# Linear attention's units reordered: the output's transposes and division one unit later, the output copied ahead of the exponentials

### What does this kernel compute?

```python
h = _layernorm(x) * (1 + ca) + sa
x = x + ga * attn(h)                 # then the second half of the block

def attn(x):                         # 16 heads of 8, 64 features a head
    q, k, v = split(x @ Wqkv + bqkv)
    qf, kf = _features(q), _features(k)          # exp(clip(proj * sqrt_2s - s, -20, 20)) * weights
    # causal, with a running state (the sums go on from chunk to chunk):
    kv_cur = cumsum(kf[..., :, None] * v[..., None, :]) + kv_state
    k_cur = cumsum(kf) + k_state
    ctx = einsum('bhtf,bhtfd->bhtd', qf, kv_cur)
    den = maximum(einsum('bhtf,bhtf->bht', qf, k_cur), 1e-06)
    return (ctx / den[..., None]).reshape(B, T, C) @ Wout + bout
```

### Which lines change?

TensorE now transposes a unit's output after the next-but-one unit's key-query products have been issued, that is, one turn of its loop later, and the transposes of a finished batch's attention come behind the feature products. VectorE divides a unit's output at the start of the next turn, ahead of the mask, and clips the first part of the features always behind the mask. ScalarE copies keys and output ahead of both exponentials in every unit; before, one of the two exponentials came ahead of them in the second and fourth unit of a set, and ahead of the output's copy in the others. No instruction is added or dropped.

```diff
@@ ScalarE
             for n in range(AUNITS):
                 s, b, j, t = unit_of(n)
                 clips = clipped_in(n)
-                if t % 2 == 1:
-                    for f, c in clips[:1]:
-                        feature_exp(f, c)
                 if turned_in(n) is not None:
                     save_att(turned_in(n))
                 if n + 1 < AUNITS:
                     save_kT(n + 1)
                 if norm_at(n, N_TURN) is not None:
                     save_xn(norm_at(n, N_TURN), bank[4])
-                if t % 2 == 0:
-                    for f, c in clips[:1]:
-                        feature_exp(f, c)
                 save_o(n)
-                for f, c in clips[1:]:
+                for f, c in clips:
                     feature_exp(f, c)
@@ TensorE
                 i = turned_in(n)
                 if n + 1 < AUNITS:
                     products(n + 1)
-                if i is not None:
-                    turn_att(i)
+                if n:
+                    turn_o(n - 1)
                 if t == 0 and s + 1 < SETS:
                     features(2 * (s + 1) + 1)
                 if t == 2 and s + 2 < SETS:
                     features(2 * (s + 2))
+                if i is not None:
+                    turn_att(i)
                 if n + 1 < AUNITS:
                     turn_k(n + 1)
...
                 values(n)
                 new_state(n)
-                turn_o(n)
                 if i is not None:
                     project(i)
+            turn_o(AUNITS - 1)
             turn_att(NB - 1)
@@ VectorE
             for n in range(AUNITS):
                 t = n % TB
                 clips = clipped_in(n)
-                if t % 2 == 1:
-                    for f, c in clips[:1]:
-                        clip_above(f, c)
+                if n:
+                    divide(n - 1)
                 if n + 1 < AUNITS:
                     mask(n + 1)
-                if t % 2 == 0:
-                    for f, c in clips[:1]:
-                        clip_above(f, c)
+                for f, c in clips[:1]:
+                    clip_above(f, c)
                 add_state(n)
                 for f, c in clips[1:]:
                     clip_above(f, c)
-                divide(n)
                 if turned_in(n) is not None:
                     residual(turned_in(n))
                 for first, work_on in ((N_STATS, statistics), (N_FIRST, norm_first), (N_SECOND, norm_second), (N_SCALE, norm_scale)):
                     if norm_at(n, first) is not None:
                         work_on(norm_at(n, first))
+            divide(AUNITS - 1)
             residual(NB - 1)
```

### What did one profiled run look like?

How to read it: one execution, slowest core, us unless ns; L and a number is a source line. 1 busy time by engine, 2 the same in 40 slices (tenths; PEclk the granted TensorE clock), 3 DMA queues, 4 the chain that set the end, 5 groups by cost and what they waited for, 6 DMA issues and landing times.

```text
span 1490.4 us, 31287 instructions
## 1 busy us (share of the span) xinstructions
PE 1206.6 (81%) x10362; PEld 841.5 (56%) x10362; DVE 1082.5 (73%) x2986; ACT 862.5 (58%) x2115; POOL 909.2 (61%) x722
## 2 busy tenths in 40 slices
PE   4884988878887499999999999999999984478840
PEld 2343656555555266666666666666666653366740
DVE  7763777777776588887988889888888875243435
ACT  3343445554554378887787877878777783132310
POOL 0225866677772465655577585766857665477773
PEclk8675999999999599999999999999999997698985
DMA  9999970000001122322223232332233221576737
GB/s 330 409 410 408 386 97 2 2 2 2 2 4 42 31 73 68 85 75 71 72 78 82 75 90 67 89 81 74 81 81 84 72 67 46 156 234 198 212 112 232
DMA packets 143915, 178.14 MB, mean 120 GB/s; under 512 B 23569, under 2 KB 106033, under 8 KB 143633
## 3 DMA queue, kind: packets, MB, share of 16 engines
q1 hardware_dynamic: 127728, 153.37, 33.8%
q0 software_dynamic: 7104, 14.66, 2.8%
q10 hardware_dynamic: 8928, 8.16, 1.9%
HBM read 58.98 MB, written 87.78 MB: 98 GB/s over the span
## 4 chain that ended last, share of the span: by engine, by line
PE 40%; DVE 21%; POOL 14%; issue 13%; ACT 7%; DMA 3%; SPq 1%; DVEq 0%; POOLq 0%; ACTq 0%
PE bank L947 29%; POOL y_rows L639 6%; PE pt_banks L1195 5%; PE pt_banks L947 3%; DVE slab_q L1651 2%; DVE work L1522 2%; POOL x_rows L630 1%; DVE sq_qkn L1534 1%; POOL k_hl L582 1%; DVE q_hl L1642 1%; DVE slab_q L1637 1%; POOL x_rows L596 1%; PE bank L1016 1%; PE bank L1075 1%; ACT angles L736 1%
## 5 line engine op out<-in xcount | busy, mean ns | idle before, releaser
L576 POOL TENSOR_TENSOR slab_k<-slab_q 128x512 f32<-128x512 f32 x128 | 210.8, 1666 | 198.5 <-DVE slab_q L1637 198.4
L1651 DVE CUSTOM_DVE_ANT_0 slab_q<-bank,const 128x128 f32<-128x128 f32 (+2 forms) x384 | 181.5, 509 | 86.9 <-PE bank L947 84.6
L808 ACT ACTIVATE slab_v<-pt_banks 128x256 f32<-128x256 f32 (+3 forms) x256 | 180.1, 703 | 109.0 <-PE pt_banks L1195 104.3
L803 ACT ACTIVATE slab_q<-slab_q,low 128x128 f32<-128x128 f32 (+2 forms) x384 | 219.1, 574 | 10.1 <-DVE low L1651 9.8
L1637 DVE TENSOR_TENSOR slab_q<-slab_k,rope 128x1024 f32<-128x1024 f32 x128 | 161.3, 1261 | 3.6 <-DMA slab_k<-slab_k 3.4
L542 POOL TENSOR_SCALAR work<-work,small 128x512 f32<-128x512 f32 x64 | 129.4, 2022 | 52.0 <-ACT work L730 49.2
L947 PE MATMUL bank<-slab_v,mod_store 128*64 128x512 f32 (+3 forms) x1024 | 152.0, 439 | 9.8 <-issue 9.8
L947 PE MATMUL bank<-k_hl,q_hl 64*128 64x256 f32 (+2 forms) x1152 | 153.3, 371 | 7.9 <-POOL k_hl L582 6.7
L1195 PE MATMUL pt_banks<-const,slab_q 128*128 128x128 f32 x1024 | 152.0, 281 | 4.7 <-ACT slab_v L808 4.7
L639 POOL DMA_INDIRECT y_rows<-slab_v,slab_q x126 | 122.6, 973 | 52.1 <-issue 37.5
L1195 PEld LDWEIGHTS pt_banks<-const,slab_q 128*128 128x128 f32 x1024 | 110.8, 141 | 43.4 <-issue 23.8
(11 more groups left out here) (300 smaller groups left out, 2658.1 us busy)
## 6 DMA issues: line engine op xcount, KB each, us to landing
x_rows<-slab_x SPq DMA_DIRECT2D x5, 13000.0 KB, 80.5
slab_k<-slab_k SPq DMA_DIRECT2D x512, 64.0 KB, 2.1
mod_store<-inv_rows SPq DMA_DIRECT2D x128, 128.0 KB
w_in<-w_rows SPq DMA_DIRECT2D x64, 128.5 KB
slab_q<-x_rows SPq DMA_DIRECT2D x126, 65.0 KB
w_in<-w_rows ACTq DMA_DIRECT2D x62, 128.5 KB
w_rows<-in_w SPq DMA_DIRECT2D x2, 2048.0 KB, 53.0
picks<-y_rows SPq DMA_DIRECT2D x4, 768.0 KB, 4.7
```

Of the source, the lines that this page charges most:

```text
L576: nc.gpsimd.tensor_tensor((q_rot, k_rot)[which][:, u % 2, :], part[:, 2 * which, :], part[:, 2 * which + 1, :], ALU.add).then_inc((q_ready ...
L803: nc.scalar.activation(pr, pr, ACT.Exp, bias=low[:, t, h:h + 1], scale=-1.0, accum_out=rsum[:, u % 2, t, h:h + 1]).then_inc(p_exp, 1)
L808: nc.scalar.activation(pt[:, :, 0:t + 1, t * P:(t + 1) * P], pt_banks[:, :, 0:(t + 1) * P].rearrange("p h (k q) -> p h k q", q=P), ACT.Cop ...
L1651: v.tensor_tensor_reduce(out=prob[t][:, h, :], in0=bank[3 + h][:, score_cols(t)], in1=mask_b[:, SEQ - n:SEQ], scale=1.0, scalar=3e38, op0= ...
```

### How fast was the old version?

| what | value |
| --- | --- |
| time, median of 3 runs | 1487.86 us (1487.08 to 1491.67) |
| profiled execution: time, span | 1492.2 us, 1490.4 us |
| mean granted TensorE clock | 0.908 |
| TensorE matmul busy | 1206.6 us (81%) |
| TensorE weight loads busy | 841.5 us (56%) |
| VectorE busy | 1082.5 us (73%) |
| ScalarE busy | 862.5 us (58%) |
| GpSimd busy | 909.2 us (61%) |

### What happened to the run time?

Run time went down by 1.1%.

The changed kernel takes 1472.65 us (median of 4 runs, 1469.9 to 1479.76) against 1489.76 us before (1487.08 to 1498.77): a ratio of 0.9892, 95% interval 0.9854 to 0.993. That is 17 us faster, inside the stated range, and 11 us less gain than forecast.

The account below looks back on a forecast made before the run. It took hand-offs between engines, not a full engine, to bound the 64 linear attention units (333 us). Saving 44 us and losing 16 gave 28 us off 1487.86: 1460 us, between 1440 and 1484.

Parts of the forecast that it names:

- Counting both copy waits as gone: TensorE in linear attention: output transposes' 31.8 us wait and state products' 12.1 us wait both vanish, 44 us saved.
- Crediting the moved transposes with it: Linear attention units: transposes placed behind the next key-query products (1.16 us) let those products cover the output's copy (0.37 us).
- gave 16 us back: VectorE reaches the division after the second clip and sometimes normalisation: about 2 us lost in each of 8 batches.
- The piece that it meant: A piece of normalisation on VectorE, such as the 1.58 us one, ahead of the division in some units.
- What the prediction put at nothing: Other divisions (0.65 us) before the next values: feature products cover half the units, key transposes mostly the others.
- the named reason: Divisions late behind VectorE's second clip and, in some units, normalisation pieces; the forecast's source of the 16 us loss.
- the rival outcome, 1507 us: Values wait for whole divisions (21 us) and normalisation pieces (42 us): 63 us added against 44 saved; slower had chance 0.10.

### Why was the prediction right in direction and too large in size?

**The main cause.** The change is faster because ScalarE copies the output and the keys before it turns to exponentials. That part alone makes the kernel 31 us faster (1459.64 us, 0.9785 of before), and TensorE's matmuls then wait 12.6 us for the two copies, where they waited 43.9. The rest of the change takes 13 us of it back: the later transposes and division. With copies first and the clips in the new order the kernel takes 1459.91 us; with the late transposes and division added, and the attention's transposes behind the feature products, which is the whole change, 1472.65 us. (Taken from each kernel's ratio to before, the loss is 9 to 16 us.)

**What the copies waited for.** The kernel before shows it in one unit:

```profile
300.11 0.66 PE L1016 MATMUL bank<-const,kf 128*128 128x128 f32 x4
...
301.27 0.65 PE L947 MATMUL bank<-sq_qkn,v_one 128*32 128x128 f32 x16
...
301.74 0.72 ACT L730 ACTIVATE work<-work,small 128x512 f32<-128x512 f32 x1 [1.61 <-DVE work L1522]
302.37 0.58 ACT L736 ACTIVATE angles<-bank 128x512 f32<-128x512 f32 x1
...
303.00 0.64 PE L947 MATMUL bank<-v_one,angles 128*64 128x9 f32 x16 [1.08 <-ACT angles L736]
```

The keys' transposes end at 300.77, but ScalarE sits for 1.61 us in front of an exponential whose clip VectorE has not made, and copies the keys (`angles`) only at 302.37. TensorE then stands idle for 1.08 us before the state products, and the output's copy and transposes come behind them. The Trainium skill has the rule behind this ("TensorE: Matmul & The Clock Gate", section "Architectural detail: the array is 16× 32×32, not 1× 128×128"): ScalarE and VectorE take their instructions strictly in order. The trace agrees: the copy starts 1.6 us after the end of the transposes that it reads, behind the exponential.

**Counting both copy waits as gone was right.** The prediction took 31.8 us of waiting for the output's copy and 12.1 us for the keys' copy as saved, 44 us. In the changed kernel 0.5 us of the first is left and the matmuls no longer wait for the second; a third wait, for a piece of normalisation ahead of transposes, fell from 5.2 to 0.7 us. Together 48 us went.

**Crediting the moved transposes with it was the misjudged step.** The prediction held that the next products cover the copy once the transposes stand behind them. They do, but the same products had covered the division before. The order with copies first and the transposes in their old place shows it at the same point of a batch:

```profile
292.25 0.64 PE L941 MATMUL bank<-v_one,angles 128*64 128x9 f32 x16
292.38 0.38 ACT L743 ACTIVATE spare<-bank 128x256 f32<-128x256 f32 x1 [0.58 <-PE bank L941]
...
295.44 0.65 PE L941 MATMUL bank<-sq_qkn,v_one 128*32 128x128 f32 x16
296.15 0.38 ACT L743 ACTIVATE spare<-bank 128x256 f32<-128x256 f32 x1 [0.58 <-PE bank L941]
...
296.58 0.44 PE L1069 MATMUL bank<-const,spare 128*128 128x128 f32 x2 [0.51 <-ACT spare L743]
296.95 1.16 PE L941 MATMUL pt_banks<-work,kf 64*128 64x128 f32 x16
297.06 0.17 DVE L1549 TENSOR_SCALAR den<-bank 128x8 f32<-128x8 f32 x1
...
297.50 0.22 DVE L1551 TENSOR_TENSOR att<-bank,den 128x64 f32<-128x64 f32 x1
```

The division, from 297.06 to 297.72, lies inside the products of 296.95 to 298.11. The copy costs 0.51 us here, in the last unit of a set, which has no state products to cover it; in the unit before, the state products (292.25, 0.64 us) cover the copy at 292.38, and in this kernel the wait is left in 16 of 64 units, 12.6 us in all. Here one stretch of products covers one hand-off. The change moved it from the long one (three VectorE instructions, 0.66 us from 297.06) to the short one (0.38 us), which an orderly ScalarE had mostly covered already.

**What came back was sized too small.** The prediction gave 16 us back, about 2 us in each batch, for divisions that stand behind pieces of normalisation; it counted on the feature products and the keys' transposes to cover the other divisions. The piece that it meant is there. Once in a batch, in six batches, the values wait 1.5 us for a division that VectorE reaches only after such a piece:

```profile
324.54 1.49 DVE L1580 SCALAR_TENSOR_TENSOR ao_all<-ao_all,std,mod_store 128x128 f32<-128x128 f32 x4
...
325.95 0.15 DVE L1551 TENSOR_SCALAR den<-bank 128x8 f32<-128x8 f32 x1
...
326.66 0.64 PE L941 MATMUL bank<-work,state 64*32 64x128 f32 x16 [1.54 <-DVE att L1553]
```

That is 9.3 us. What the prediction put at nothing is the rest. The values' wait for the division rose from 0.8 to 22.6 us in 45 units, mostly by 0.2 to 0.3 us each: in units without feature products the keys' transposes end before the division does, which leaves 0.32 us. The keys' transposes wait 6.2 us for the copy of a finished batch's attention, the projection, which the output's transposes used to precede, waits 2.7 us for the state, and 6.6 us are waits for nothing that the profile names. Together 37 us came back against 48 us gone. Even the named reason was worth no time when it was taken away: with three of the four pieces moved behind the division the wait halved to 10.8 us and the kernel took 1479.08 us, no faster.

**What the sum had no term for.** By these rows only 11 us of waiting were saved, as TensorE's idle time in the units shows: 51.8 us before, 40.4 after. The other 8 us of the stretch's 19.7 are matmuls that took less time, 261.87 us instead of 270.19, at a granted clock of 0.97 instead of 0.96. The prediction had no such term, so it is partly luck that its range was kept.

**Why the rival outcome, 1507 us, did not come.** It needed 63 us of new waits: 0.65 us in half of the units and 1.3 us behind each of four pieces in a batch. The keys' transposes cover half of the division, which left 0.32 us in the units without feature products; and of the four pieces only one cost 1.5 us, while units with another piece waited mostly 0.3 us or less. A loss came in another way. With the late transposes and division but exponentials still ahead of the copies, the kernel took 1537.17 us, 47 us slower than before: the division and the mask now stand ahead of every clip, the exponentials wait 150.7 us for clips instead of 98.4, and the copies wait behind them. The parts do not add up (31 us gained, 47 us lost, 17 us gained together): in these runs the later transposes went with a gain only where the copies came first.

**What stays open.** How the 13 us spread over the batch. Two batches at a granted clock of 1.00, in the changed kernel and then with the copies alone:

```profile
261.69:300.42 38.73, 33.48 (x542) 23.60 (x536) 33.46 (x86) 23.08 (x45) 30.86 (x22) 1.00 0.01 2
```

```profile
297.50:334.22 36.72, 33.70 (x540) 23.49 (x538) 32.52 (x86) 22.66 (x45) 30.75 (x22) 1.00 0.01 2
```

At the same clock the later transposes and division cost 2.0 us a batch, all of it idle time of TensorE. With the last unit of each batch put back alone the kernel took 1468.71 us, and such a batch 38.34 us; with the first unit alone 1468.56 us and 38.00 us. Neither median is told apart from 1472.65, and in the batches they win 0.4 and 0.7 us of the 2.0. Both units together were not tried, so where the rest is lost is not shown. Nor is it shown what made the order with late copies 47 us slower, the transposes or the clips behind the mask, which moved along with them.

### What carries over to other kernels?

On an engine that works in order, put the short instruction that the busiest engine is waiting for ahead of any instruction that itself waits for a third engine; this alone was worth 2% here. A list of waits names only the copy; what made it late is the instruction ahead of it, which the timeline shows. Before moving work behind a block of matmuls to hide a hand-off, look at what that block hides already: here it covered one hand-off at a time, and the longer of the two was the better use of it. When a change has two parts, time each alone, since here one part was worth more than the whole.

### What did the runs show of the hardware?

The same matmuls ran at different granted clocks in these kernels. In the units the mean was 0.96 of full speed before, 0.97 after, 0.99 to 1.00 with the copies first and the transposes in their old place, and 0.88 with the late transposes behind late copies; 1.00 is the level of 2.4 GHz, and the lower means are mixes with the level of 1.2 GHz. The clock was highest where TensorE waited least and lowest where it waited most, but it did not follow the waits strictly: with the first unit of a batch at once TensorE was idle for 33.5 us of the units at 0.96, with the last unit as before for 37.5 us at 0.99. In the changed kernel a batch took 39.77 us at 0.96 and 38.73 us at 1.00, with matmuls busy for 34.88 and 33.48 us. The matmuls of all units were busy for 270.19 us before and 258.11 us with the copies first alone, so some 12 of that kernel's 36.8 us in the units are not waits but matmuls that ran faster. In the kernel with the first unit of a batch at once, a batch's projection and the products behind it fell into a stretch with a granted clock of 0.66:

```profile
303.00:308.00 5.00, 4.98 (x40) 4.24 (x42) 3.40 (x8) 1.21 (x3) 4.26 (x3) 0.66 0.02 3
```

In it the projection took 1.95 us, where one at a granted clock of 1.00 took 1.13 us in the changed kernel; in the 8 us ahead of it the matmuls had been busy for 6.68 us, at 1.00.
